# One-hots by single-scalar compares, a first product in whole fp32 and weight parts moved between engines in a two-layer graph network

## The chip, the core and the metric

The kernel runs on one core of a Trainium2 chip. A core has TensorE (matrix products into PSUM), VectorE, ScalarE and GpSimd (elementwise work), and SyncE, whose queue (SP) issues most of the transfers; ScalarE's queue issues some too. The metric is the device time of one execution in microseconds (us): the median of three runs.

## What is computed

`x` has 256 nodes of 512 features, and `src`, `dst` hold 4352 edges. Layer 0 makes an adjacency matrix of zeros and ones out of the edges and sends a linear map through a polynomial of it. Layer 1 is two graph convolutions over the counted edges, with 2048 hidden features, and a norm over groups of 64.

```
h = maximum(layernorm(x), 0)
adj[row, col] = adj[col, row] = 1;  adj = adj + eye;  adj = adj / max(row_sum, 1)
q = h @ W + b
x = x + relu(dw0*q + dw1*adj@q + dw2*adj@adj@q + dw3*adj@adj@adj@q)
h = maximum(layernorm(x), 0)
conv(x, W, b) = segment_sum(x[src] * norm, dst) @ W + b     # norm = dinv[src]*dinv[dst]
z = relu(conv(h, W1, b1));  z = conv(z, W2, b2)
x = x + z / max(norm of each group of 64, 1e-12)
```

All is fp32 to a tolerance that single-pass products don't reach, so most fp32 operands are split into a high part (type fp32r) and a low part (what is left of it), and a product is the sum of three: high by high, high by low, low by high.

## The kernel before

The nodes lie in two tiles of 128 partitions (`t` or `s`, 0 and 1). Every engine has its own list of instructions, written out in program order, and semaphores order the lists among each other; there is no scheduler. An engine that waits holds up all that stands behind in its list.

- **Front.** GpSimd writes `column` (the numbers 0 to 255, each twice) and `row` (L301, L303); VectorE makes the unit matrix `eye` (L518). VectorE then builds one-hots of the edges' ends: the edge numbers, as bf16, are laid out in pairs, and one instruction compares up to two pairs of slots with `column` (L533; a slot is 128 edges, 34 slots in all; ring of 6 pairs). TensorE multiplies the one-hots of source and target, which counts the edges (L814), into `ps_count`. In between VectorE takes the statistics of x (L541), ScalarE normalizes (L394), TensorE transposes (L829), ScalarE writes the high part of the transposed features (L400) and VectorE the low part (L556). TensorE starts with 18 filler products (L804).
- **Weights.** W, W1 and W2 come as nine units of 1 MB through three raw buffers. ScalarE writes each unit's high part in four copies (`wt_hi`, L384), GpSimd the low part in four subtractions (`wt_lo`, L319; one of them on VectorE, L621). A raw buffer is loaded anew when both are done.
- **First product and polynomial.** `q` is 12 split products of 512 columns per node tile, and a split bias (L781, from `q_terms`). TensorE transposes the counts (L841, L845), VectorE makes the adjacency `s_adj` and its row sums (L565), and the polynomial `B` in the adjacency comes out of two products (L862) with parts from ScalarE and VectorE. `b_sum` (L608) is split into `b_hi` (ScalarE, L435) and `b_lo` (VectorE, L612), and B times q goes to `ps_bq`; ScalarE's relu (L444) ends the layer.
- **Second norm.** VectorE and GpSimd add the residual (L669, L357); statistics, a power on GpSimd (L362), scale, shift; ScalarE writes `node_hi` (L457), VectorE `node_lo` (L664). Degrees (`deg`, `dinv`, `deg_root`) are worked out on the side: `dinv_eye` (L617) and a product give the row `dinv_row` (L447), and a split `deg_root` times a split `bias2` starts the last product.
- **Main piece.** TensorE sums over the edges (`ps_agg`), then for 16 blocks `j` of 128 hidden features makes the hidden block (12 products) and two steps later its projection (9 products). ScalarE's relu writes `z_sb` (L475), VectorE `z_hi` and `z_lo` (L705, L707). ScalarE's copies and GpSimd's low parts of the later units run beside it.
- **Tail.** The last products (L997), the norm over groups and the stores.

Of the kernel before, what the change touches and what calls it, by code (L numbers as in the profile page):

```python
# [20 lines left out]
def gnn_block(nc, x, src, dst, w, b, dw, w1, b1, w2, b2, out):  # L52
# [10 lines left out]
    PAIRS = ET // 2  # L63
    assert ET % 2 == 0 and NT == 2
    ONEHOTS = 6
# [7 lines left out]
    WARM_START = 18  # L73
    WARM_NORM = 8, 6


    UNITS = 1 + 2 * UPM
    RAW = 3

    SLOTS = UNITS - 2  # L80
    slot = [u if u < SLOTS else u - SLOTS for u in range(UNITS)]

    with ExitStack() as ctx:
# [3 lines left out]
        def sem(name):  # L87
# [7 lines left out]
        temp = sb("temp", [P, NT, D])  # L95
        feat_hi = sb("feat_hi", [P, DT, N], F32R)
# [6 lines left out]
        onehots = sb("onehots", [P, ONEHOTS, 2, N, 2], BF16)  # L103
# [6 lines left out]

        b_sum = temp[:, 1, :].rearrange("p (t n) -> p t n", n=N)
        s_w1 = work[:, 0, :].rearrange("p (t n) -> p t n", n=N)
        b_hi = sb("b_hi", [P, NT, N], F32R)
        b_lo = sb("b_lo", [P, NT, N], F32R)
        column = sb("column", [P, N, 2], BF16)
        row = sb("row", [P, NT])
        ones_r = sb("ones_r", [P, P], F32R)
        eye = sb("eye", [P, NT, N])
        ident_b = sb("ident_b", [P, P], BF16)

        filler = ones_r[:].bitcast(BF16)
        edge_i = sb("edge_i", [P, 2, ET], I32)
        edge_b = sb("edge_b", [P, PAIRS, 2, 2], BF16)
        ready = sb("ready", [P, 1])

        bias0 = temp[0:1, 0, :]
        bias0_hi = b_hi[0:1].rearrange("p t n -> p (t n)")
        bias0_lo = b_lo[0:1].rearrange("p t n -> p (t n)")

        deg_root_parts = s_adj[0:1].rearrange("p t n -> p (t n)")  # L130
        bias2 = sb("bias2", [1, D])
        bias2_hi = poly_hi[0:1].rearrange("p t n -> p (t n)")
        bias2_lo = poly_lo[0:1].rearrange("p t n -> p (t n)")
# [11 lines left out]
        var_eps2, rstd2, scale2, shift2 = (  # L145
            sb(n, [P, NT]) for n in ("var_eps2", "rstd2", "scale2", "shift2"))
# [7 lines left out]
        dinv = sb("dinv", [P, NT])  # L154
        dinv_eye = work[:, 1, 0:N].rearrange("p (t n) -> p t n", n=P)
        dinv_row = sb("dinv_row", [P, N])

# [3 lines left out]
        floor_scale = sb("floor_scale", [P, NT])  # L161
        deg_root = sb("deg_root", [P, NT])
        root_hi = sb("root_hi", [P, NT], F32R)
        root_lo = sb("root_lo", [P, NT])
        ps = [ctx.enter_context(nc.psum_tensor(f"bank{i}", [P, 512], F32)) for i in range(8)]


# [857 lines left out]
```

## Time and profile before

| | |
|---|---|
| runs | 108.65 us median of 3 (108.58 to 110.26) |
| profiled execution | span 107.2 us, 1599 instructions |
| PE (TensorE) | 88.8 us busy, 83% |
| DVE (VectorE) | 81.5 us, 76% |
| ACT (ScalarE) | 44.1 us, 41% |
| POOL (GpSimd) | 66.4 us, 62% |
| DMA | 10.63 MB, mean 99 GB/s |
| chain that ended last | PE 53%, DVE 32%, POOL 6%, issue 5% |

Times in the rows are us from the span's start. An engine's busy share is a mean over stages with different limits; the chain of waits tells which engine the end hung on at each moment.

### The profile page before, as it was taken

Reading aid. Unit: us, or ns where it says so; the run is one execution under the profiler, and the core shown is the slowest. Engines: PE = TensorE matmul, PEld = TensorE weight load, DVE = VectorE, ACT = ScalarE, POOL = GpSimd, SP = SyncE. Lnnn points to the kernel's source line nnn. Section 1 sums busy time; section 2 is a strip of 40 time slices with the busy share of each in tenths; the row PEclk is TensorE's granted clock in tenths of the full one; section 3 lists DMA queues with packets and bytes.
Section 4 is the critical chain, followed back from the end, with each engine's and each line's share of the span. In section 5 each row is a group of like instructions: output and inputs, shape, how many; then the busy total and the mean of one; then the engine's idle time right before and its main releaser. Section 6 shows DMA issues by size and latency. Waiting matters only on the chain.

```text
span 107.2 us, 1599 instructions
## 1 busy us (share of the span) xinstructions
PE 88.8 (83%) x567; PEld 74.7 (70%) x567; DVE 81.5 (76%) x130; ACT 44.1 (41%) x88; POOL 66.4 (62%) x60
## 2 busy tenths in 40 slices
PE   6869995839999697279999999999999999999000
PEld 4535783426886375166999999999999999999000
DVE  0597999998989997998928999969996222226890
ACT  1603679201959473152566551187411111116500
POOL 7475599993999935990669999899991000000050
PEclk9999999999999999655599999999999999999955
DMA  3699910191018166004600005970000000000014
GB/s 32 151 361 403 387 55 0 21 329 47 0 6 317 71 130 261 0 0 149 251 0 0 0 0 193 309 287 2 0 0 0 6 0 0 0 0 0 0 49 147
DMA packets 6091, 10.63 MB, mean 99 GB/s; under 512 B 690, under 2 KB 1218, under 8 KB 6084
## 3 DMA queue, kind: packets, MB, share of 16 engines
q1 hardware_dynamic: 5794, 10.51, 29.3%
q8 instruction: 4, 0.07, 0.3%
q10 hardware_dynamic: 290, 0.02, 0.2%
q14 instruction: 3, 0.02, 0.1%
HBM read 10.01 MB, written 0.52 MB: 98 GB/s over the span
## 4 chain that ended last, share of the span: by engine, by line
PE 53%; DVE 32%; POOL 6%; issue 5%; ACT 1%; DVEq 0%; POOLq 0%
PE bank L781 49%; DVE onehots L533 12%; POOL column L301 3%; PE bank L997 2%; PE bank L862 2%; DVE b_lo L612 2%; DVE work L617 2%; DVE poly_lo L624 2%; POOL rstd L314 1%; DVE temp L656 1%; DVE temp L759 1%; DVE node_lo L664 1%; DVE scale L645 1%; POOL rstd L362 1%; DVE stats L541 1%
## 5 line engine op out<-in xcount | busy, mean ns | idle before, releaser
L319 POOL TENSOR_TENSOR wt_lo<-raw,wt_hi 128x512 fp32r<-128x512 f32 x35 | 51.1, 1492 | 7.7 <-ACT wt_hi L384 7.7
L384 ACT ACTIVATE wt_hi<-raw 128x512 fp32r<-128x512 f32 x36 | 20.5, 619 | 4.9 <-DMA raw<-in_L_gnn_W 4.9
L705 DVE CAST z_hi<-z_sb 128x256 fp32r<-128x256 f32 x16 | 13.0, 811 | 12.4 <-ACT z_sb L475 12.4
L781 PE MATMUL bank<-feat_hi,wt_hi 128*128 128x256 f32 x64 | 17.7, 303 | 0.0
L781 PE MATMUL bank<-feat_hi,wt_lo 128*128 128x256 f32 x64 | 17.4, 300 | 0.0
L533 DVE TENSOR_TENSOR onehots<-edge_b,column 128x2048 bf16<-128x2048 bf16 (+1 forms) x10 | 16.4, 1691 | 0.2
L475 ACT ACTIVATE z_sb<-bank,bias 128x256 f32<-128x256 f32 x16 | 7.5, 472 | 20.9 <-PE bank L781 20.9
L707 DVE TENSOR_TENSOR z_lo<-z_sb,z_hi 128x256 fp32r<-128x256 f32 x16 | 15.6, 974 | 0.6
L781 PE MATMUL bank<-wt_hi,z_lo 128*128 128x256 f32 (+1 forms) x48 | 15.4, 320 | 0.0
L781 PE MATMUL bank<-wt_hi,z_hi 128*128 128x256 f32 (+1 forms) x48 | 15.3, 319 | 0.0
L781 PE MATMUL bank<-wt_lo,z_hi 128*128 128x256 f32 (+1 forms) x48 | 15.2, 317 | 0.0
L814 PE MATMUL bank<-onehots 128*128 128x256 bf16 x68 | 11.3, 318 | 4.6 <-DVE onehots L533 4.5
L371 POOL TENSOR_TENSOR work<-temp,x_sb 128x256 f32<-128x256 f32 x2 | 1.4, 722 | 21.5 <-DVE temp L759 21.5
L781 PEld LDWEIGHTS bank<-feat_hi,wt_hi 128*128 128x128 f32 x64 | 13.4, 210 | 0.3 <-issue 0.3
L781 PEld LDWEIGHTS bank<-feat_hi,wt_lo 128*128 128x128 f32 x64 | 13.5, 211 | 0.0
L814 PEld LDWEIGHTS bank<-onehots 128*128 128x128 bf16 x68 | 7.0, 111 | 9.3 <-DVE onehots L533 5.1
L781 PE MATMUL bank<-feat_lo,wt_hi 128*128 128x256 f32 x64 | 10.3, 283 | 0.0
L781 PEld LDWEIGHTS bank<-wt_hi,z_hi 128*128 128x128 f32 x48 | 9.1, 190 | 0.8
L781 PEld LDWEIGHTS bank<-wt_hi,z_lo 128*128 128x128 f32 x48 | 9.1, 189 | 0.6
L781 PEld LDWEIGHTS bank<-wt_lo,z_hi 128*128 128x128 f32 x48 | 9.0, 188 | 0.7
L781 PEld LDWEIGHTS bank<-feat_lo,wt_hi 128*128 128x128 f32 x64 | 8.8, 192 | 0.0
L804 PE MATMUL bank<-ones_r 128*128 128x256 bf16 x32 | 5.9, 356 | 1.0 <-DVE ones_r L515 1.0
(138 smaller groups left out, 131.5 us busy)
## 6 DMA issues: line engine op xcount, KB each, us to landing
raw<-in_L_gnn_W SPq DMA_DIRECT2D x9, 1024.0 KB, 6.1
x_sb<-in_x SPq DMA_DIRECT2D x2, 256.0 KB, 4.4
out<-work SPq DMA_DIRECT2D x4, 128.0 KB, 1.8
edge_i<-in_dst ACTq DMA_DIRECT2D x1, 17.0 KB, 1.8
edge_i<-in_src SPq DMA_DIRECT2D x1, 17.0 KB, 2.0
dw_sb<-_L_gnn_diffusion_weights ACTq DMA_DIRECT2D x1, 2.0 KB, 4.2
temp<-in_L_gnn_b ACTq DMA_DIRECT2D x1, 2.0 KB
bias_rows<-in_L_gnn_b SPq DMA_DIRECT2D x1, 8.0 KB, 10.9
```

What stands on the lines that cost most here:

```text
L301: nc.gpsimd.iota(column[:], [[1, N], [0, 2]], base=0, channel_multiplier=0, allow_small_or_imprecise_dtypes=True).then_inc(iota_done, 1)
L319: nc.gpsimd.tensor_tensor(wt_lo[:, slot[u], c, :], raw[:, u % RAW, c, :], wt_hi[:, slot[u], c, :].bitcast(F32), ALU.subtract).then_inc(lo_ ...
L384: nc.scalar.activation(wt_hi[:, slot[u], c, :], raw[:, u % RAW, c, :], ACT.Copy).then_inc(hi_done[u], 1)
L475: nc.scalar.activation(z_sb[:, j % ZR, :], ps_z[j % ZR][:, 0:N], ACT.Relu, bias=bias1[:, j:j + 1]).then_inc(z_done, 1)
L533: nc.vector.tensor_tensor(onehots[:, q % ONEHOTS:q % ONEHOTS + n].rearrange("p q s v e -> p (q s) v e"), edge_b[:, q:q + n].rearrange("p q ...
L612: nc.vector.tensor_tensor(b_lo[:, t, :], b_sum[:, t, :], b_hi[:, t, :].bitcast(F32), ALU.subtract).then_inc(b_lo_done, 1)
L617: nc.vector.tensor_scalar(dinv_eye[:, t, :], ident, dinv[:, t:t + 1], None, ALU.mult).then_inc(dinv_eye_done, 1)
L705: nc.vector.tensor_copy(z_hi[:, j % ZR, :], z_sb[:, j % ZR, :]).then_inc(z_hi_done, 1)
L707: nc.vector.tensor_tensor(z_lo[:, j % ZR, :], z_sb[:, j % ZR, :], z_hi[:, j % ZR, :].bitcast(F32), ALU.subtract).then_inc(z_lo_done, 1)
L781: last = nc.tensor.matmul(bank, stationary, moving, start=start and i == 0, stop=stop and i == len(terms) - 1, skip_group_check=skip_group ...
L804: nc.tensor.matmul(bank[:, 0:N], filler[:, 0:P], filler, start=True, stop=True)
L814: last = nc.tensor.matmul(ps_count[s][:, 0:N], onehots[:, q % ONEHOTS, 0, s * P:(s + 1) * P, e], onehots[:, q % ONEHOTS, 1, :, e], start=q ...
```

## The change

- **One-hots.** One instruction now makes one one-hot of one slot: `column` (256 numbers, bf16) is compared with a per-partition scalar, the slot's edge number as fp32. That is 68 instructions of 128x256 into a ring of 12 slots. The statistics and the shift stand between slots at fixed places, the bias product, the transposes and chunks of the first product behind fixed slots on TensorE.
- **First product.** `feat0` and `W` stay whole fp32: no split, one product per 128 features and node tile (`q_chunk`), and one bias product per tile. W has a raw buffer for itself until the product is done. `deg_root` times `bias2` is whole fp32 too. `b_sum` stays in PSUM.
- **Weights.** W1 and W2 units alternate. GpSimd makes the low parts of the first two units, VectorE those of the other six, two per step of the main piece. GpSimd starts only when all one-hots are made, and takes nothing between the first half of the second unit and the end of the aggregation (`agg_lo_done`).
- **Loads.** Both edge loads go through ScalarE's queue, x and W first through SP's. The third W1/W2 unit waits for the first product, `bias2` for the counts.
- **Second norm.** VectorE adds both residuals; (variance + eps) times degree goes to one power on GpSimd.
- **ScalarE's order.** `dinv_row` and two weight copies now stand ahead of the layer's relu.

```diff
-    GROUPS = [2] * ((PAIRS - 3) // 2) + [1] * (PAIRS - (PAIRS - 3) // 2 * 2)
+    RING = 12
+    UNITS = [k * UPM + i for i in range(UPM) for k in range(2)]
+    POOL_UNITS = 2
+    STATS_AT, SHIFT_AT = (4, 6), 14
+    BIAS_AT, TURN_AT, Q_AT = 3, (18, 20), (28, 31)
...
+            pool.wait_ge(onehot_done, ET)
+            low_part(pool, nc.gpsimd, UNITS[0], 0)
...
+            for c in range(DT - 1, DT):
+                low_part(pool, nc.gpsimd, UNITS[0], c)
+            for c in range(2):
+                low_part(pool, nc.gpsimd, UNITS[1], c)
...
+            pool.wait_ge(agg_lo_done, DT)
+            for c in range(2, DT):
+                low_part(pool, nc.gpsimd, UNITS[1], c)
...
-                nc.vector.tensor_tensor(
-                    onehots[:, q % ONEHOTS:q % ONEHOTS + n].rearrange("p q s v e -> p (q s) v e"),
-                    edge_b[:, q:q + n].rearrange("p q s e -> p (q s) e").unsqueeze(2).broadcast_to(full),
-                    column[:].unsqueeze(1).broadcast_to(full), ALU.is_equal).then_inc(onehot_done, n)
+                nc.vector.tensor_scalar(onehots[:, e % RING, 0, :], column[:], edge_f[:, 0, e:e + 1], None,
+                                        ALU.is_equal)
+                nc.vector.tensor_scalar(onehots[:, e % RING, 1, :], column[:], edge_f[:, 1, e:e + 1], None,
+                                        ALU.is_equal).then_inc(onehot_done, 1)
...
+                i = POOL_UNITS + j // 2
+                if i < len(UNITS):
+                    for c in range(j % 2 * 2, j % 2 * 2 + 2):
+                        low_part(dve, nc.vector, UNITS[i], c)
...
+            def q_chunk(t, c):
+                pe.wait_ge(feat0_done, c // 2 + 1)
+                pe.wait_ge(w_in, 16)
+                product(ps_q[t][:], [(feat0[:, c, t * P:(t + 1) * P], w_sb[:, c, :])],
+                        q_ps_done if c == DT - 1 else None, start=False, stop=c == DT - 1)
...
+                if i == RAW - 1:
...
+                    sp.wait_ge(counted, ET)
+                    sp.dma_start(bias2, b2.rearrange("(o k) -> o k", o=1)).then_inc(bias2_in, 16)
+                    sp.wait_ge(q_ps_done, NT)
+                if i >= RAW:
+                    sp.wait_ge(hi_done[i - RAW], DT)
+                    sp.wait_ge(lo_done[i - RAW], DT)
```

On VectorE, where the one-hots end and the counts are taken over, the list before is:

```order
L533 TENSOR_TENSOR onehots<-edge_b,column 128x2048 x5
L533 TENSOR_TENSOR onehots<-edge_b,column 128x1024 x3
L556 TENSOR_TENSOR feat_lo<-bank,feat_hi 128x512 x2
L561 CAST count_b<-bank 128x256
L565 SCALAR_TENSOR_TENSOR s_adj,row_sum<-bank,eye 128x256 x2
```

The same place in the changed list, from the last two compares on:

```order
L431 TENSOR_SCALAR onehots<-column,edge_f 128x256
L433 TENSOR_SCALAR onehots<-column,edge_f 128x256
L454 CAST ident_b<-eye 128x128
L457 CAST count_b<-bank 128x256
L460 SCALAR_TENSOR_TENSOR s_adj,row_sum<-bank,eye 128x256 x2
```

The low part of the features is gone from between the compares and the counts, and the small cast `ident_b` came there from the start.

On ScalarE, from the degrees to the second norm, the list before (`temp` out of a bank is the layer's relu, `work` of L420 a term of the polynomial, `s_adj` of L451 the row of degree roots):

```order
L431 ACTIVATE deg<-bank 128x1 x2
L384 ACTIVATE wt_hi<-raw 128x512
L435 ACTIVATE b_hi<-temp 128x256 x2
L412 ACTIVATE node_hi<-bank 128x512
L438 ACTIVATE poly_hi<-bias 1x512
L384 ACTIVATE wt_hi<-raw 128x512 x2
L444 ACTIVATE temp<-bank,r_inv 128x512 x2
L447 ACTIVATE dinv_row<-bank 128x256
L384 ACTIVATE wt_hi<-raw 128x512
L451 ACTIVATE s_adj<-bank 1x512
```

And changed:

```order
L353 ACTIVATE deg<-bank 128x1 x2
L313 ACTIVATE wt_hi<-raw 128x512
L357 ACTIVATE b_hi<-bank 128x256 x2
L343 ACTIVATE node_hi<-bank 128x512
L360 ACTIVATE dinv_row<-bank 128x256
L313 ACTIVATE wt_hi<-raw 128x512 x2
L366 ACTIVATE temp<-bank,r_inv 128x512 x2
L369 ACTIVATE root_row<-bank 1x256
```

`dinv_row` moved from behind the relu to ahead of it, and the two weight copies that stood ahead of the relu now stand behind `dinv_row`.

On GpSimd, from the degrees' power to the end, before:

```order
L342 TENSOR_TENSOR dinv<-deg,minus_half 128x2
L345 TENSOR_TENSOR deg_root<-deg,dinv 128x2
L347 CAST root_hi<-deg_root 128x2
L349 TENSOR_TENSOR root_lo<-deg_root,root_hi 128x2
L351 TENSOR_SCALAR floor_scale<-dinv 128x2
L319 TENSOR_TENSOR wt_lo<-raw,wt_hi 128x512 x3
L357 TENSOR_TENSOR x_sb<-temp,x_sb 128x512
L362 TENSOR_TENSOR rstd<-var_eps,minus_half 128x1 x2
L319 TENSOR_TENSOR wt_lo<-raw,wt_hi 128x512 x24
```

And changed:

```order
L277 TENSOR_TENSOR dinv<-deg,minus_half 128x2
L279 TENSOR_TENSOR deg_root<-deg,dinv 128x2
L280 TENSOR_SCALAR floor_scale<-dinv 128x2
L218 TENSOR_TENSOR wt_lo<-raw,wt_hi 128x512 x3
L290 TENSOR_TENSOR scale<-var_deg,minus_half 128x1 x2
L218 TENSOR_TENSOR wt_lo<-raw,wt_hi 128x512 x2
```

Of the 24 low parts behind the two powers two are left, which wait for the aggregation's end; the others stand on VectorE.

## Rows read from the trace of the kernel before

**Rows 1.** Chain of waits, merged: start us, us until the next, engine and line.

```profile
4.95 1.23 DVE onehots L533
6.17 1.21 DVE stats L541 x2
...
16.41 7.35 DVE onehots L533 x4
23.75 1.20 DVE feat_lo L556 x2
...
50.09 47.43 PE bank L781 x336
```

**Rows 2.** Timeline of TensorE, counts: start us, us, line, shapes, [idle before].

```profile
10.12 3.27 PE L814 MATMUL bank<-onehots 128*128 128x256 bf16 x16
...
13.66 1.07 PE L814 MATMUL bank<-onehots 128*128 128x256 bf16 x8
...
23.81 0.63 PE L814 MATMUL bank<-onehots 128*128 128x256 bf16 x4 [1.05 <-DVE onehots L533]
```

**Rows 3.** Chain of waits, ahead of the second norm.

```profile
34.81 1.86 DVE work L617 x2
36.67 0.60 DVE wt_lo L621
37.27 1.67 DVE poly_lo L624
38.94 0.61 DVE x_sb L669
```

**Rows 4.** The page's costliest groups: count, busy us, mean ns, idle before.

```profile
L384 ACT ACTIVATE wt_hi<-raw 128x512 fp32r<-128x512 f32 x36 | 20.5, 619 | 4.9 <-DMA raw<-in_L_gnn_W 4.9
...
L533 DVE TENSOR_TENSOR onehots<-edge_b,column 128x2048 bf16<-128x2048 bf16 (+1 forms) x10 | 16.4, 1691 | 0.2
```

**Rows 5.** Timeline of VectorE: `eye`, one weight low part, one z_lo.

```profile
3.85 0.62 DVE L518 TENSOR_SCALAR eye<-column,row 128x256 f32<-128x256 bf16 x2 [2.88 <-POOL row L303]
...
36.59 0.68 DVE L621 TENSOR_TENSOR wt_lo<-raw,wt_hi 128x512 fp32r<-128x512 f32 x1
...
55.48 0.43 DVE L707 TENSOR_TENSOR z_lo<-z_sb,z_hi 128x256 fp32r<-128x256 f32 x1
```

**Rows 6.** The page's DMA issues: size, median us from issue to landing.

```profile
raw<-in_L_gnn_W SPq DMA_DIRECT2D x9, 1024.0 KB, 6.1
...
dw_sb<-_L_gnn_diffusion_weights ACTq DMA_DIRECT2D x1, 2.0 KB, 4.2
```

**Rows 7.** Timeline of TensorE: split products of q, then fp32 ones of deg_root.

```profile
31.40 1.09 PE L781 MATMUL bank<-wt_hi,feat_lo 128*128 128x512 f32 x4
...
37.37 0.60 PE L901 MATMUL bank<-eye,root_hi 128*1 128x128 f32 x4
```

**Rows 8.** Timelines of VectorE and ScalarE behind the counts.

```profile
27.18 0.97 DVE L580 TENSOR_SCALAR poly_lo<-s_adj,r_lo 128x256 fp32r<-128x256 f32 x2
...
35.46 1.26 ACT L444 ACTIVATE temp<-bank,r_inv 128x512 f32<-128x512 f32 x2 [0.78 <-PE bank L781]
```

**Rows 9.** Timeline of GpSimd in the second norm.

```profile
40.76 0.57 POOL L362 TENSOR_TENSOR rstd<-var_eps,minus_half 128x1 f32<-128x1 f32 x1 [2.36 <-DVE var_eps L638]
...
42.64 5.39 POOL L319 TENSOR_TENSOR wt_lo<-raw,wt_hi 128x512 fp32r<-128x512 f32 x4
```

**Rows 10.** Timeline of VectorE in the second norm.

```profile
42.70 1.23 DVE L645 TENSOR_TENSOR scale<-rstd,dinv 128x1 f32<-128x1 f32 x1 [0.45 <-POOL rstd L362]
...
48.35 0.76 DVE L664 SCALAR_TENSOR_TENSOR node_lo<-temp,node_hi 128x256 fp32r<-128x256 f32 x2
```

**Rows 11.** Windows, TensorE: us, busy us in all, PE's (instructions), granted clock, DMA share, GB/s.

```profile
44.00:46.00 2.00, 0.46 (x2) 0.50 0.00 0
...
52.00:54.00 2.00, 2.00 (x12) 0.54 0.33 122
```

**Rows 12.** Timeline of ScalarE in the main piece, a copy behind a late load.

```profile
69.17 1.15 ACT L384 ACTIVATE wt_hi<-raw 128x512 fp32r<-128x512 f32 x2 [3.83 <-DMA raw<-in_L_gnn_W]
```

More of the change, by code:

```diff
@@ L62, in gnn_block @@
     PER = D // P
-    PAIRS = ET // 2
-    assert ET % 2 == 0 and NT == 2
-    ONEHOTS = 6
-    GROUPS = [2] * ((PAIRS - 3) // 2) + [1] * (PAIRS - (PAIRS - 3) // 2 * 2)
+    assert NT == 2
     HALF = D // 2
+    RING = 12
     ZR = 3
-    AGG_ORDER = *range(1, DT), 0
[L73 to L81, printed above, removed]
+    LAG = 2
+    RAW = 3
+    WARM_START = 18
+    WARM_NORM = 8, 8
+    UNITS = [k * UPM + i for i in range(UPM) for k in range(2)]
+    SLOTS = len(UNITS) - 1
+    place = {u: i for i, u in enumerate(UNITS)}
+    POOL_UNITS = 2
+    STATS_AT, SHIFT_AT = (4, 6), 14
+    BIAS_AT, TURN_AT, Q_AT = 3, (18, 20), (28, 31)
+    AGG_ORDER = *range(1, DT), 0
     with ExitStack() as ctx:
@@ L463, in _ @@
                 nc.scalar.activation(feat_hi[:, c, :], work_feat(c), ACT.Copy).then_inc(agg_hi_done, 1)
-            for c in range(2):
-                split_hi(5, c)
+            for c in range(2, DT):
+                high_part(UNITS[2], c)
             for j in range(HT):
@@ L509, in mine @@
                 return own[0]
-            def after(ins):
-                dve.wait_ge(dve_own, mine(ins))
-            nc.vector.memset(ones_r[:].bitcast(F32), 1.0).then_inc(ones_done, 1)
+            nc.vector.memset(ones, 1.0).then_inc(ones_done, 1)
             dve.wait_ge(iota_done, 2)
             for t in range(NT):
-                nc.vector.tensor_scalar(eye[:, t, :], column[:, :, 0], row[:, t:t + 1], None,
+                nc.vector.tensor_scalar(eye[:, t, :], column[:], row[:, t:t + 1], None,
@@ new lines, in _ @@
+            for e in range(ET):
+                if e in STATS_AT:
+                    t = STATS_AT.index(e)
+                    dve.wait_ge(x_in[t], 16)
+                    n_stats = mine(nc.vector.bn_stats(stats[:, t, :], x_sb[:, t, :]))
+                if e == STATS_AT[-1] + 1:
+                    dve.wait_ge(dve_own, n_stats)
+                    for t in range(NT):
+                        n_aggr = mine(nc.vector.bn_aggr(mean_var[:, t, :], stats[:, t, :]))
+                if e == STATS_AT[-1] + 2:
+                    dve.wait_ge(dve_own, n_aggr)
+                    nc.vector.tensor_scalar(var_eps[:], mean_var[:, :, 1], EPS, None, ALU.add).then_inc(var_done, 1)
+                if e == SHIFT_AT:
+                    dve.wait_ge(rstd_done, 1)
+                    nc.vector.scalar_tensor_tensor(out=shift[:], in0=mean_var[:, :, 0], scalar=-1.0, in1=rstd[:],
+                                                   op0=ALU.mult, op1=ALU.mult).then_inc(shift_done, 1)
+                onehot(e)
@@ L944, in hidden @@
             def hidden(j):
[L945 removed]
+                pe.wait_ge(lo_done[place[j // PER]], DT)
                 pe.wait_ge(z_done, j - ZR + 1)
```

465 lines of the change are left out of this document (179 added, 286 removed).

## Prediction

> **What bounds it now.** I read the chain of waits first. It has three long pieces [rows 1]: VectorE builds one-hots from 4.95 to 23.75 us, the layers' front and the second norm fill 24 to 50 us, and TensorE then works without a break from 50.09 for 47.43 us, to 97.52. What is left, 9.7 us of tail to the span's 107.2, has the same instructions in both kernels. So the question is how early the 47.43 us piece starts, and whether it stays unbroken. I cut the time ahead of it at two marks: the end of the last count matmul, 23.81 + 0.63 = 24.44 us [rows 2], and the start of the sum that makes the second norm's input, 38.94 us [rows 3].
>
> The sum below is made against the profiled execution's span, 107.2 us. The median of the runs is 108.65, 1.45 above it; I take that difference as the same for both kernels.
>
> **The front, to the last count.** Removed: ten compares, 16.4 us in all, at a mean of 1691 ns [rows 4], though the first, which nothing disturbs, takes 1.23 us [rows 1]; GpSimd's low parts ran beside most of the rest. Also removed: two subtractions behind the compares, 1.20 us on the chain [rows 1]. Added: 68 compares of 128x256 with a per-partition scalar. No row shows this form in bf16 on both sides. The nearest is the pair that makes `eye`, the same operation into fp32: 0.62 us for two at about 0.35 each, so a start-to-start of 0.27 us [rows 5]. Two subtractions with fp32 sources that nothing disturbs show the price of an element at the plain rate: 0.68 us for 512, 0.43 for 256 [rows 5], so 0.25 us per 256 and a fixed part of 0.18. `eye` with 0.35 is below that, so it runs at two elements a step: 0.125 us for the elements, and 0.145 fixed in the start-to-start. With contiguous bf16 in and out I take a further halving of the element part: 0.063 + 0.145 = 0.208 us, 14.1 us for 68. The bounds: 0.27 (18.4 us) if the rate stays as in `eye`, below it 0.17 (11.6 us) if the fixed part shrinks, and 0.40 (27 us) at the plain rate.
>
> The Trainium skill, "VectorE: DVE Perf Modes", the perf-mode tier table, gives bf16 tensor_scalar in SBUF four elements a cycle, which is the halving I take; its section on the TRN2 errata speaks against the edit, since every SBUF instruction pays a fixed cost and 68 small ones pay it 68 times. By its 58 cycles plus 64 an estimate is 127 ns each, 8.6 us; by the 150 cycles that it also names, 15.2 us. The fixed part of the `eye` row lies between the two.
>
> The start: the second edge load now stands second in ScalarE's queue, while x goes through SP's. The small load that stood in that place took 4.2 us to land [rows 6], so from an issue near 1.1 us the edges are there at 5.3 us, against a first compare at 4.95 before. VectorE then needs 14.1 us and about 1.9 for the norm's statistics (1.21 [rows 1] and four tiny operations): done at 21.3.
>
> TensorE has its own account. The spacing of its matmuls shows 1.2 GHz up to 13.4 us, whatever the page's clock digits say there: 16 counts take 3.27 us, 0.2 each, and the eight from 13.66 on take 1.07, 0.11 each [rows 2]. An fp32 matmul stands in the trace as two records: two one-row fp32 products of 128 columns make four records in 0.60 us with a last one of 0.27, so 0.11 per record and 0.22 per product [rows 7]; 512 columns are then 0.85 us at 2.4 GHz and 1.7 at 1.2. The bias pair after the fourth slot thus costs 3.4 us, and TensorE comes to the fifth slot at about 10.5 us. Before, the clock rose behind those 16 counts; I take a rise between 13 us, as before, and 16. At 0.43 per slot before and 0.24 after it, with transposes (0.95) and two product chunks (1.7) in between, the last count ends between 21.4 and 22.9. Both engines come out near each other, so the end barely hangs on the compare's fixed cost: **22.1 us, 2.3 earlier.**
>
> **From the last count to the second norm's input.** Before: 38.94 - 24.44 = 14.5 us. The first product is eight fp32 chunks of 0.85, 6.8 us, where 24 split matmuls of 0.23 (four in 1.09 less the end's overlap [rows 7]) took 5.5. Three lie ahead of the transposes, five behind. My walk, in us after the count: chunk and transposes 1.3, the chain of reciprocal and polynomial parts to 3.7 (27.18 + 0.97 - 24.44, as before [rows 8]), first polynomial to 4.3, chunk and degree to 5.6, second polynomial to 6.6, two chunks to 8.35, twelve matmuls of 0.23 to 11.15. Before, ScalarE's relu behind the same product started at 35.46 - 24.44 = 11.0 [rows 8], so nothing is won here: what b_lo saves by reading PSUM, TensorE's chunks take back. Then ScalarE's order counts. The row of inverse roots and two weight copies of 0.6 [rows 4] now stand ahead of relu; the row waits for VectorE's dinv_eye, 1.86 us beside GpSimd [rows 3]. That puts relu at 13.3 and the sum at 14.2, with a little for one GpSimd low part that may overlap it. On VectorE the weight part (0.60) and bias2's low part (1.67) ahead of the sum are gone [rows 3], which is why the later relu does not lose. **0.3 gained**; from 1.0 gained to 0.5 lost if dinv_eye is held longer.
>
> **The second norm.** Before: from 38.94 to the last low part at 48.35 + 0.76 = 49.11, 10.2 us. Four GpSimd low parts from 42.64 on [rows 9] stretch VectorE: a 128x1 product takes 1.23 us [rows 10]. After, GpSimd has only the two powers to do. Walk: sum, statistics and variance 1.8 (38.94 to 40.76); the second sum (0.6) may hold the power, 0.57 alone [rows 9], so it ends at 3.0; second statistics 1.2; second power behind the norm (taken as the sum's 0.6) to 5.2; then 0.1, two halves 0.76 [rows 10], norm 0.6, two halves 0.76: 7.4. **2.8 gained**; 3.6 if the powers are not held, 1.8 if GpSimd's last part runs into it.
>
> **The main piece.** Low parts on VectorE: 0.60 each [rows 3], two per step beside the cast and the subtraction of z, 0.43 at most [rows 5]: 2.1 us of the 3.0 that TensorE takes per step (47.43 over 16). GpSimd is idle, so little of it is stretched. ScalarE copies in order and can stand before a load: the fifth unit waits for the second one's low parts, is issued about 5.6 us into the piece and lands 5.2 to 6.1 later (the median is 6.1 [rows 6]), at about 11. The z copy behind it then comes at 12 and its low part at 13.2; TensorE wants that at 14.5. ScalarE waited 3.83 us for a load before too [rows 12] and TensorE did not stop. I take nothing, and up to 2 us as the bound.
>
> **The clock there.** It was at half from 44 to 46 and back during 52 to 54, with a mean of 0.54 [rows 11]: the piece's first 3.8 us ran at 1.2 GHz, which cost half of that. In the changed kernel TensorE also waits ahead of the piece, so it will start at half speed again and stay there for 3.8 us, as before, to 7. **0.7 lost**, from 0 to 1.6.
>
> **Sum:** -2.3 - 0.3 - 2.8 + 0.7 = -4.7; span 102.5, and 104.0 us for the run.
>
> **Rivals.**
> - *The compares stay at two elements a step.* For it: the only such row is `eye`'s. Against: its output was fp32 and its input strided. VectorE would end at 25.6, the last count at 26.2, 4.1 later than forecast: 108.1, no change. Chance 0.12.
> - *The compares run at the plain rate.* Then 0.40 each, counts to 35, about 117 us: slower. It decides from 0.30 us per compare on, since the time is 104.0 plus 68 times the excess over 0.208. Against it speaks `eye` with its scalar. Chance 0.04.
> - *The clock does not rise in the front*, since the one-row bias product breaks the dense stretch: counts at 0.43 to the end and chunks at 1.7 give 28.4, and with the next stage slowed some 111. Against: counts run densely behind it. Chance 0.03.
> - *The gain is partly given back in the main piece*, by the load order or VectorE's double duty: 1 to 3 us, 105 to 107. Chance 0.10.
>
> **Numbers.** My own case has 0.71 and 102 to 105.8 as its range. The range of 8 in 10 takes in the fourth rival and the edge of the first: 101.6 to 107.6. A measurement of this kernel tells about 2% from no change, so faster is below 106.5: 0.71 and most of the fourth, 0.78. Within 2%: the first and the rest of the fourth, 0.15. Slower: the second and the third, 0.07.
>
> **What would show it.** Compare start-to-start of 0.21; last count near 22; an fp32 chunk in two records of 0.43; relu behind dinv_row and two weight copies, about 13.3 after the count; the 128x1 operations of the second norm back from 1.23 us to the 0.2 of any tiny operation; the main piece at 47.4 to 49 us without a gap on TensorE. Wrong would be: compares over 0.27, a count matmul still 0.21 apart after 17 us, or a TensorE gap in the main piece.

## The result, and the profile after

The changed kernel takes 101.91 us (median of four runs, 101.58 to 102.68) where the kernel before took 109.46 on the same chip: a ratio of 0.9372, with a 95% interval from 0.9309 to 0.9435. The forecast of 104.0 was 2.1 us too high; its range, 101.6 to 107.6, holds the time, and the direction was right. The profiled execution of after has a span of 100.9 us and took 102.68; the other three had spans of 99.8 to 100.3, so the profile shows the longest of the four.

The same marks as ahead of the prediction, in us of the profiled executions. "Count" is the end of the last count matmul, "sum" the start of the sum that makes the second norm's input, "low" the end of the last low part of the norm, "main" the piece from the first hidden product to the last of the stretch that TensorE works through.

| kernel | count | count to sum | sum to low | low to main | main | span | us, median | ratio to before [95%] |
|---|---|---|---|---|---|---|---|---|
| before | 24.44 | 14.50 | 10.17 | 0.98 | 47.43 | 107.2 | 109.46 | 1 |
| forecast | 22.1 | 14.2 | 7.4 | with the clock: 48.1 + 1.0 | | 102.5 | 104.0 | |
| after | 20.99 | 14.22 | 7.22 | 1.44 | 47.30 | 100.9 | 101.91 | 0.9372 [0.9309, 0.9435] |
| strided | 24.82 | 14.12 | 7.22 | 0.79 | 47.00 | 103.7 | 106.14 | 0.9662 [0.9580, 0.9745] |
| bias_late | 22.09 | 14.24 | 7.22 | 1.44 | 47.28 | 102.0 | 103.74 | 0.9439 [0.9372, 0.9506] |
| free_front | 25.93 | 13.77 | 7.22 | 1.57 | 47.02 | 105.2 | 106.52 | 0.9688 [0.9609, 0.9766] |
| free_norm | 21.36 | 14.11 | 9.34 | 1.34 | 47.02 | 102.9 | 104.24 | 0.9487 [0.9413, 0.9561] |
| pool_lows | 20.96 | 14.23 | 7.21 | 1.99 | 47.91 | 102.1 | 103.80 | 0.9520 [0.9458, 0.9582] |
| q_short | 21.43 | 14.04 | 7.21 | 1.44 | 47.31 | 101.1 | 102.57 | 0.9400 [0.9328, 0.9472] |
| b_hold | 24.73 | 14.52 | 6.04 | 1.51 | 54.45 | 111.0 | 112.67 | 1.0303 [1.0197, 1.0410] |
| b_hold_order | 24.45 | 14.52 | 6.05 | 1.43 | 52.76 | 108.9 | 110.65 | 1.0118 [1.0018, 1.0218] |
| relu_first | 21.01 | 11.78 | 7.15 | 1.77 | 47.14 | 98.6 | 100.41 | 0.9207 [0.9148, 0.9265] |
| no_fill | 21.03 | 11.78 | 7.15 | 1.01 | 48.24 | 98.9 | 100.89 | 0.9197 [0.9137, 0.9257] |
| fill_between | 21.08 | 11.79 | 7.15 | 0.78 | 47.12 | 97.6 | 99.39 | 0.9076 [0.9013, 0.9140] |
| fill_only | 21.03 | 14.13 | 7.22 | 1.80 | 47.02 | 100.9 | 102.90 | 0.9506 [0.9455, 0.9557] |

From before to after the marks give -3.45, -0.28, -2.95, +0.46 and -0.13: -6.35 together, where the two spans differ by 6.3. So two places carry the gain, the front with its one-hots and the second norm. In the rows of the kernel before and of its two variants (b_hold, b_hold_order) "sum" is taken from the chain of waits, 0.07 us later than the instruction's own start; in after the two agree.

The page of after: the share of the span by engine on the chain, then two groups (count, busy us, mean ns, idle before).

```profile
PE 72%; DVE 12%; ACT 4%; DMA 3%; issue 3%; POOL 2%; ACTq 0%; DVEq 0%; POOLq 0%
...
L218 DVE TENSOR_TENSOR wt_lo<-raw,wt_hi 128x512 fp32r<-128x512 f32 x24 | 15.4, 685 | 0.0
...
L433 DVE TENSOR_SCALAR onehots<-column,edge_f 128x256 bf16<-128x256 bf16 x34 | 9.2, 272 | 0.0
```

The timeline of VectorE in after, first and last compares (start us, us, line). They start 0.196 us apart (seven from 18.05 to 19.42), where the compares before took 16.4 us in all [rows 4]:

```profile
4.82 0.29 DVE L431 TENSOR_SCALAR onehots<-column,edge_f 128x256 bf16<-128x256 bf16 x1
...
18.05 0.27 DVE L431 TENSOR_SCALAR onehots<-column,edge_f 128x256 bf16<-128x256 bf16 x1
...
19.42 0.27 DVE L433 TENSOR_SCALAR onehots<-column,edge_f 128x256 bf16<-128x256 bf16 x1
```

The timeline of TensorE in the front of after, which answers to [rows 2]: the bias pair takes 1.98 us, the counts behind it run at half speed up to 12.4 us, and a whole-fp32 chunk (two records) stands ahead of the last counts.

```profile
6.85 1.98 PE L659 MATMUL bank<-bias,ones_r 1*128 1x512 f32 x4
8.77 5.49 PE L680 MATMUL bank<-onehots 128*128 128x256 bf16 x30
...
19.53 1.02 PE L659 MATMUL bank<-raw,temp 128*128 128x512 f32 x2
20.39 0.60 PE L680 MATMUL bank<-onehots 128*128 128x256 bf16 x4
```

ScalarE ahead of the sum, with the wait that its order makes (compare [rows 8]):

```profile
33.18 0.39 ACT L360 ACTIVATE dinv_row<-bank 128x256 f32<-128x256 f32 x1 [3.05 <-PE bank L753]
33.46 1.14 ACT L313 ACTIVATE wt_hi<-raw 128x512 fp32r<-128x512 f32 x2
34.50 1.26 ACT L366 ACTIVATE temp<-bank,r_inv 128x512 f32<-128x512 f32 x2
```

VectorE in the second norm. The shift, a 128x1 operation, takes 0.16 us, where [rows 10] show 1.23 for such a one:

```profile
35.21 0.76 DVE L515 TENSOR_TENSOR x_sb<-temp,x_sb 128x512 f32<-128x512 f32 x1 [2.83 <-ACT temp L366]
...
38.21 0.16 DVE L533 SCALAR_TENSOR_TENSOR shift<-mean_var,scale 128x1 f32<-128x1 f32 x1 [0.45 <-POOL scale L290]
...
41.67 0.76 DVE L546 SCALAR_TENSOR_TENSOR node_lo<-temp,node_hi 128x256 fp32r<-128x256 f32 x2
```

The chain of waits into the main piece, and the windows of TensorE around it (us, busy us in all, PE's with its instructions, granted clock, DMA share, GB/s). The chain passes through the first z, but TensorE's stop there is only about 0.1 us (its busy time from 49 to 50 is 0.91); the rest, 41.50 us, is unbroken as in [rows 1]. The clock is at half as in [rows 11]:

```profile
40.90 2.93 PE bank L659 x12
43.87 4.05 PE bank L659 x22
47.94 0.48 ACT z_sb L391
...
49.19 0.44 DVE z_lo L585
49.67 41.50 PE bank L659 x300
```

```profile
36.00:38.00 2.00, 1.95 (x9) 1.00 0.65 251
...
42.00:44.00 2.00, 1.96 (x10) 0.50 0.00 0
44.00:46.00 2.00, 2.00 (x10) 0.50 0.04 8
46.00:48.00 2.00, 2.00 (x17) 0.87 0.00 0
```

### The profile page after: what moved, and what is told of

It reads as the page before. It is cut to its first block, busy times and chain, and to the rows that moved or that the text cites. A ratio compares the mean times of both kernels' runs of the same rounds, so it can differ in the third digit from the quotient of the medians.

```text
span 100.9 us, 1612 instructions
## 1 busy us (share of the span) xinstructions
PE 89.0 (88%) x553; PEld 71.8 (71%) x553; DVE 67.8 (67%) x207; ACT 40.8 (40%) x82; POOL 18.6 (18%) x29
## 4 chain that ended last, share of the span: by engine, by line
PE 72%; DVE 12%; ACT 4%; DMA 3%; issue 3%; POOL 2%; ACTq 0%; DVEq 0%; POOLq 0%
PE bank L659 55%; PE bank L680 11%; DMA edge_i<-in_dst 3%; PE bank L721 2%; PE bank L837 2%; POOL scale L290 2%; DVE work L510 2%; DVE temp L631 1%; ACT wt_hi L313 1%; PE bank L694 1%; DVE s_adj L460 1%; DVE x_sb L515 1%; PE bank L753 1%; DVE z_hi L583 1%; DVE stats L519 1%
## 5 line engine op out<-in xcount | busy, mean ns | idle before, releaser
L313 ACT ACTIVATE wt_hi<-raw 128x512 fp32r<-128x512 f32 x32 | 18.5, 621 | 5.4 <-DMA raw<-in_L_gnn_W 5.4
L659 PE MATMUL bank<-feat_hi,wt_hi 128*128 128x256 f32 x64 | 17.2, 298 | 0.0
L218 DVE TENSOR_TENSOR wt_lo<-raw,wt_hi 128x512 fp32r<-128x512 f32 x24 | 15.4, 685 | 0.0
L583 DVE CAST z_hi<-z_sb 128x256 fp32r<-128x256 f32 x16 | 5.1, 318 | 15.3 <-ACT z_sb L391 15.3
L218 POOL TENSOR_TENSOR wt_lo<-raw,wt_hi 128x512 fp32r<-128x512 f32 x8 | 10.1, 1281 | 17.5 <-DVE onehots L433 9.3
L680 PE MATMUL bank<-onehots 128*128 128x256 bf16 x68 | 11.8, 311 | 0.3 <-DVE onehots L433 0.3
L680 PEld LDWEIGHTS bank<-onehots 128*128 128x128 bf16 x68 | 6.4, 110 | 6.9 <-DVE onehots L433 3.8
L433 DVE TENSOR_SCALAR onehots<-column,edge_f 128x256 bf16<-128x256 bf16 x34 | 9.2, 272 | 0.0
L431 DVE TENSOR_SCALAR onehots<-column,edge_f 128x256 bf16<-128x256 bf16 x34 | 9.2, 271 | 0.0
```

What stands on the lines that cost most here:

```text
L218: engine.tensor_tensor(wt_lo[:, place[u] % SLOTS, c, :], raw[:, place[u] % RAW, c, :], wt_hi[:, place[u] % SLOTS, c, :].bitcast(F32), ALU. ...
L313: nc.scalar.activation(wt_hi[:, place[u] % SLOTS, c, :], raw[:, place[u] % RAW, c, :], ACT.Copy).then_inc(hi_done[place[u]], 1)
L431: nc.vector.tensor_scalar(onehots[:, e % RING, 0, :], column[:], edge_f[:, 0, e:e + 1], None, ALU.is_equal)
L433: nc.vector.tensor_scalar(onehots[:, e % RING, 1, :], column[:], edge_f[:, 1, e:e + 1], None, ALU.is_equal).then_inc(onehot_done, 1)
L583: nc.vector.tensor_copy(z_hi[:, j % ZR, :], z_sb[:, j % ZR, :]).then_inc(z_hi_done, 1)
L659: last = nc.tensor.matmul(bank, stationary, moving, start=start and i == 0, stop=stop and i == len(terms) - 1, skip_group_check=skip_group ...
```

## The experiments

Each verdict goes by the ratio to the kernel before on the same chip, and by the marks of the table.

**1. The rate of the compares (strided).** `column` is laid out with gaps of one element, as in the kernel before; nothing else changes.

```diff
-        column = sb("column", [P, N], BF16)
+        column2 = sb("column2", [P, N, 2], BF16)
+        column = column2[:, :, 0]
```

> The changed kernel with one edit: the numbers 0 to 255 lie in every second place of `column`, as in the kernel before, so a compare reads a strided bf16 source. Theory (the compare takes the four-element rate because both sides are dense bf16): start-to-start rises from 0.196 us to the 0.27 of `eye`, VectorE ends its compares at about 24.7 us where it ended at 19.7, the last count moves from 20.99 to about 25, and the run is 3.5 to 4.5 us longer, 105 to 106.5 us. Rival (the compares are bound by a fixed cost, not by the element rate): start-to-start stays below 0.21 and the time does not move.

The last compare of strided, in the timeline of VectorE; 23 of them start 0.263 us apart:

```profile
17.74 0.35 DVE L432 TENSOR_SCALAR onehots<-column,edge_f 128x256 bf16<-128x256 bf16 x1
...
23.78 0.35 DVE L434 TENSOR_SCALAR onehots<-column,edge_f 128x256 bf16<-128x256 bf16 x1
```

The difference, 0.067 us for 256 elements, is the halving that the prediction took from `eye` (0.063). The Trainium skill, "VectorE: DVE Perf Modes", the perf-mode tier table, gives bf16 tensor_scalar in SBUF four elements a cycle; the two rows agree. Dense numbers alone do not give the short compare: `eye` in after reads the dense `column` too, but writes fp32, and its two instructions still take 0.35 us each and start 0.27 apart. The count ends 3.8 us later, and the time is 3.1% longer (0.9662 over 0.9372). In the profiled execution 1.05 us of the 3.8 come back, most of it because the granted clock was back at 45.2 here, ahead of the main piece at 46.95.

**2. Where the bias pair stands (bias_late).** The one-row fp32 pair moves from the fourth slot to the 23rd.

```diff
-    BIAS_AT, TURN_AT, Q_AT = 3, (18, 20), (28, 31)
+    BIAS_AT, TURN_AT, Q_AT = 22, (18, 20), (28, 31)
```

> The changed kernel with the one-row fp32 bias pair behind slot 22 where it stood behind slot 3. In the changed kernel's trace the clock was up from 5.5 us, fell at 9.0 behind the pair and was back at 12.4. Theory (the one-row pair drops the clock, and the half-speed counts behind it delay the last count): no fall near 9 us, counts 0.11 us apart once it is up, TensorE waits for compares, and the last count hangs on VectorE: about 20.5 against 20.99, so only 0.3 to 0.6 us are won; a fall after the late pair would give that back. Rival (the fall is a matter of when the execution starts, not of the pair): the fall near 9 us is there again.

The window of 10 to 12 us has the clock at full speed in bias_late (first fence) and at half in after (second fence):

```profile
10.00:12.00 2.00, 2.00 (x12) 1.00 1.05 409
```

```profile
10.00:12.00 2.00, 2.00 (x11) 0.50 1.05 407
```

So in these profiles the fall goes with the early pair, as the theory said; there is one profile of bias_late, and the mean clocks of the other runs (0.930 to 0.963 in after, 0.932 to 0.954 here) do not tell the two kernels apart. And yet the late pair wins nothing: the count ends 1.1 us later, where 0.3 to 0.6 earlier was expected, and the time is 0.7% longer, with intervals that overlap. With the pair early, TensorE's slow counts lie beside VectorE's compares, which end at 19.6 either way; late, its 1.9 us stand among the counts that are wanted last.

**3. GpSimd held back in the front (free_front).** The first three low parts no longer wait for the last one-hot.

```diff
-            pool.wait_ge(onehot_done, ET)
-            low_part(pool, nc.gpsimd, UNITS[0], 0)
+            for c in range(DT - 1):
+                low_part(pool, nc.gpsimd, UNITS[0], c)
```

> The changed kernel with the first unit's first three GpSimd low parts free to run as soon as their high parts are there (13.9 to 17.3 us), beside the compares, not held until the last compare. Theory (a compare at this rate and a GpSimd subtraction shut each other out for a whole instruction): compares beside them take 1.2 us and more or wait, VectorE ends 2 to 3 us later than 19.7, the last count moves to 22.5 or later: 1 to 2.5 us longer. Rival (the two share SBUF without loss, as the holding back assumes nothing): the compares stay at 0.196 us and the time is the same to 0.3 us.

Two compares of free_front on VectorE, and GpSimd's row beside them:

```profile
17.97 0.27 DVE L429 TENSOR_SCALAR onehots<-column,edge_f 128x256 bf16<-128x256 bf16 x1
18.16 1.35 DVE L431 TENSOR_SCALAR onehots<-column,edge_f 128x256 bf16<-128x256 bf16 x1
19.44 1.35 DVE L429 TENSOR_SCALAR onehots<-column,edge_f 128x256 bf16<-128x256 bf16 x1
20.71 0.27 DVE L431 TENSOR_SCALAR onehots<-column,edge_f 128x256 bf16<-128x256 bf16 x1
```

```profile
18.08 2.63 POOL L218 TENSOR_TENSOR wt_lo<-raw,wt_hi 128x512 fp32r<-128x512 f32 x2 [2.67 <-ACT wt_hi L311]
```

One compare gets through per GpSimd instruction: it takes 1.35 us instead of 0.27. Three low parts make the one-hots end 3.25 us later (22.94 against 19.69). The last count moves by more, 4.9 us: behind TensorE's two waits of 1.08 us for these compares the granted clock was at half from 21.2 to 24.6. The Trainium skill, "SBUF — State Buffer", section "SBUF: two separate sides", says that the two engines share a port pair under an exclusive lock held for the whole instruction; these rows agree. The time is 3.4% longer than after's.

The kernel before had the same disturbance. Timelines of VectorE and GpSimd there: an undisturbed compare of four slots, then three of two slots each beside three low parts:

```profile
7.77 1.22 DVE L533 TENSOR_TENSOR onehots<-edge_b,column 128x2048 bf16<-128x2048 bf16 x1
...
18.63 5.12 DVE L533 TENSOR_TENSOR onehots<-edge_b,column 128x1024 bf16<-128x1024 bf16 x3
```

```profile
19.81 5.10 POOL L319 TENSOR_TENSOR wt_lo<-raw,wt_hi 128x512 fp32r<-128x512 f32 x3
```

Half the size takes 1.71 us there instead of 1.22 for the whole. Undisturbed, two old compares start 1.135 us apart (9.674 and 10.809), which is 0.28 a slot, where two new compares take 0.39. By an estimate from these rows all 34 slots would take 9.7 us in the old form without GpSimd's low parts, less than the 13.3 of the new. So what the front gained hangs on GpSimd being held back, and not on the new form of the compare being quicker by itself. A run of the old compares with GpSimd held back was not made; in the kernel before, four of the seven low parts beside the compares are W's, which its first product wants and the whole-fp32 one does not.

**4. GpSimd held back in the norm (free_norm).** The wait ahead of the last two low parts of the second unit goes.

```diff
-            pool.wait_ge(agg_lo_done, DT)
```

> The changed kernel without the wait for the aggregation's end: the last two GpSimd low parts of the second unit run directly behind the second norm's two powers (about 40.3 to 42.9 us). Theory (GpSimd's low parts stretch the second norm's VectorE work): shift, norm and the four halves of node_lo stand behind them, the last low part moves from 42.43 to 44 to 45, the run is 1 to 2.5 us longer. Rival (what made the norm shorter is that VectorE does both sums and the power takes the degree in, not the held GpSimd): within 0.3 us.

VectorE in the norm of free_norm, and GpSimd beside it:

```profile
40.59 1.21 DVE L532 SCALAR_TENSOR_TENSOR shift<-mean_var,scale 128x1 f32<-128x1 f32 x1 [0.45 <-POOL scale L290]
41.73 1.83 DVE L545 SCALAR_TENSOR_TENSOR node_lo<-temp,node_hi 128x256 fp32r<-128x256 f32 x2
```

```profile
40.53 2.74 POOL L218 TENSOR_TENSOR wt_lo<-raw,wt_hi 128x512 fp32r<-128x512 f32 x2
```

Two instructions each wait for one of GpSimd's, 1.05 us (1.21 less 0.16) and 1.07 (1.83 less 0.76): together the 2.1 us by which the norm is longer. The span grows by 2.0 us; the median time is 1.2% longer than after's, with intervals that just overlap.

**5. The hold alone, in the kernel before (b_hold, b_hold_order).** Both put the hold ahead of GpSimd's late units; b_hold also takes unit 5 ahead of unit 3 (the two lines with `range`; b_hold_order has the first line alone).

```diff
+            pool.wait_ge(agg_lo_done, DT)
-            for u in (3, 5, 4, *range(6, UNITS)):
+            for u in (5, 3, 4, *range(6, UNITS)):
```

> The kernel before with one edit: GpSimd's six late units of low parts wait for the last aggregation low part of VectorE, and the unit that the main piece reads first is taken first. Theory (GpSimd's 2.5 us subtractions slow VectorE's norm by sharing its access): from the second norm's sum to the last norm low part 10.2 us becomes 7.2 to 7.6, front and work between as before, so 2 to 2.8 us less than the kernel before (about 107 us beside 109.5). Rival (the low parts then come too late for the main piece, which stops on wt_lo): the norm shortens the same, but the main piece grows by 1 to 3 us and the time is 108.5 to 110. Rival (the pow steps of GpSimd, and not the subtractions, hold the norm): norm stays above 9.5, no gain.

> The kernel before with the hold alone: GpSimd's late low parts wait for VectorE's last aggregation low part, in their old order of units (3, 5, 4, ...), which b_hold had changed as well. b_hold shortened the norm (sum to last low part 10.2 to 6.0 us) and lost 7 us in the main piece. Theory (the hold itself is what the main piece cannot pay for while GpSimd makes the low parts: the raw buffers come free some 7 us later): the main piece still grows by 3 us or more, time 108.5 to 112. Rival (it was the changed order that kept the buffer of unit 3 for 5 us longer): the main piece grows by under 2 us, the norm's 3 to 4 us are kept, time 105.5 to 108.

The norm falls by 4.1 us, more than the change gained, and neither kernel gains: the times are 3.0% and 1.2% longer than before's, the second close to the noise (its interval begins at 1.0018). The waits of TensorE in the main piece of b_hold_order, and GpSimd's row:

```profile
PE bank L782 <- POOL wt_lo L319: 4.8, 1, 4.8
```

```profile
49.05 21.30 POOL L319 TENSOR_TENSOR wt_lo<-raw,wt_hi 128x512 fp32r<-128x512 f32 x16 [6.35 <-DVE feat_lo L698]
```

The low parts start at 49.05 instead of 42.64 [rows 9]; the first projection wants unit 5, which stands behind the four parts of unit 3. With unit 5 first (b_hold) the stop moves: the buffer of unit 3 comes free late, and the chain of waits goes through the load into it.

```profile
49.39 10.77 POOL wt_lo L319 x8
60.23 5.41 DMA raw<-in_L_gnn_W
65.92 0.28 issue
66.20 0.61 ACT wt_hi L385
66.81 0.37 ACT z_sb L476
...
67.82 1.38 DVE z_lo L708
69.25 32.00 PE bank L782 x216
```

My theory for b_hold (2 to 2.8 us won) fell: the size of the norm's gain was too small and the price in the main piece was missing. The rival had that price, but at 1 to 3 us where the main piece grew by 7.0. Of the second run's two cases the first holds: the hold cannot be paid for in the old order of units.

**6. The late low parts back on GpSimd (pool_lows).** The changed kernel, with hold and new order of units, but all low parts on GpSimd.

```diff
-    POOL_UNITS = 2
+    POOL_UNITS = 8
+            for u in UNITS[2:]:
+                for c in range(DT):
+                    low_part(pool, nc.gpsimd, u, c)
```

> The changed kernel with all late low parts on GpSimd, behind the last aggregation low part, instead of on VectorE. Theory (moving them to VectorE only makes room, the two holds carry the gain): front and norm as in the changed kernel (last count at 21.0, sum at 35.2, low part at 42.4), main piece 47.3 to 47.8, time 101.5 to 102.8. Rival (GpSimd is too slow for the first units of the main piece, four parts of 1.5 to 2.5 us for some 6 us of TensorE a unit): TensorE waits for wt_lo in the main piece, 1 to 4 us in all, time 103 to 106.

TensorE's waits here in the main piece:

```profile
PE bank L662 <- DVE z_lo L588: 0.9, 1, 0.9
PE bank L662 <- POOL wt_lo L218: 0.6, 1, 0.6
```

The time is 1.6% longer than after's (0.9520 over 0.9372). It lies in the rival's range, but TensorE's wait for low parts is shorter than the rival's 1 us, and the main piece is only 0.1 us above the theory's range: 0.6 us is TensorE's wait for a low part, 0.55 a later start of the main piece (low to main 1.99), where the clock had fallen at 36.7. GpSimd has as many late parts as in b_hold_order (26 against 24), and the main piece grows by 0.6 us instead of 5.3. So the move to VectorE is the smaller part of what makes the hold affordable. The larger part lies in what else differs: W1 and W2 units are loaded, copied and split in turn, as the main piece reads them; half of the first W2 unit is made ahead of the hold; and W has a buffer of its own. I take the order of the units as the main one of these; no run separates them, and unit 5 first in the kernel before (b_hold) did not help.

**7. The price of whole fp32 (q_short).** Two of the eight chunks are left out.

```diff
-            q_chunk(1, 2)
-            q_chunk(1, 3)
```

> The changed kernel without the last two of the eight whole-fp32 chunks of the first product (second row block, chunks 2 and 3 of the sum are left out, so q is incomplete). It prices the chunks that stand between the last product with S and B q. Theory (the fp32 product is nearly free since it fills waits of TensorE): at most 0.5 us from the last count to the sum, time 101.4 to 102. Rival (TensorE is the bound there and each chunk of two 0.43 us passes is on the path): sum 0.9 to 1.7 us earlier, time 100.2 to 101.

Count to sum falls from 14.22 to 14.04 us, and the time does not. The two chunks, 1.73 us of TensorE, lie beside the wait for dinv_eye and dinv_row; they are nearly free in this order of ScalarE. Even the last product of B and q, which stands behind them on TensorE, ends only 0.2 us earlier against the count (11.04 us behind it instead of 11.25).

**8. ScalarE's order (relu_first).** The relu goes ahead of `dinv_row` and the two copies; one low part more waits for the aggregation.

```diff
+            for t in range(NT):
+                act.wait_ge(bq_ps_done, t + 1)
+                nc.scalar.activation(temp[:, t, :], ps_bq[t][:], ACT.Relu,
+                                     scale=r_inv[:, t:t + 1]).then_inc(relu_done, 1)
             act.wait_ge(dinv_ps_done, 1)
             nc.scalar.activation(dinv_row[:], ps_dinv, ACT.Copy).then_inc(dinv_row_done, 1)
             for c in range(1, 3):
                 high_part(UNITS[1], c)
-            for t in range(NT):
-                act.wait_ge(bq_ps_done, t + 1)
-                nc.scalar.activation(temp[:, t, :], ps_bq[t][:], ACT.Relu,
-                                     scale=r_inv[:, t:t + 1]).then_inc(relu_done, 1)
```

> The changed kernel with ScalarE's two relu steps of the first layer ahead of dinv_row and two weight copies, and one more low part of GpSimd behind the aggregation. Theory (ScalarE's wait for dinv's product, 3.05 us, and the two copies lie on the path to the second norm's sum): the relu begins 1.5 to 2.5 us earlier than 34.5, the sum likewise, and the time falls by 1 to 2 us, to 100 to 101. Rival (the sum is earlier, but dinv_row or the copies that now come later stop the aggregation or the shift): sum at 33 to 33.7, last norm low part still 42 or later, time 101.5 to 102.5.

ScalarE in relu_first:

```profile
32.07 1.26 ACT L360 ACTIVATE temp<-bank,r_inv 128x512 f32<-128x512 f32 x2 [1.93 <-PE bank L658]
33.23 0.38 ACT L363 ACTIVATE dinv_row<-bank 128x256 f32<-128x256 f32 x1
```

The relu starts 2.4 us earlier, only 0.3 us of that is lost again behind the norm (low to main 1.77 instead of 1.44), and the time is 1.8% shorter than after's (0.9207 over 0.9372): the change's own order of ScalarE had cost about 2 us.

**9. The clock ahead of the main piece (no_fill, fill_between, fill_only).** In relu_first the second eight filler products run from 36.86 to 38.6 us, from 37.07 on at half clock, while the aggregation's first operand is ready at 36.73. no_fill takes them out of relu_first (`WARM_NORM = 8, 0`). fill_between puts them behind the aggregation's first four products, where TensorE waits for a low part; fill_only does the same in the changed kernel.

```diff
-            keep_warm(ps_z[1], WARM_NORM[1])
...
                     product(ps_agg[c][:, 0:N], [(node_hi[:, s, c * P:(c + 1) * P], m_t[:, s, :])],
                             start=s == 0, stop=False)
+                if s == 0:
+                    keep_warm(ps_z[1], WARM_NORM[1])
```

> relu_first without the second group of eight filler products ahead of the aggregation. In relu_first the fillers run at half clock from 36.9 to 38.6 us while the first half of the norm's high part is ready at 36.73, and TensorE then reaches the last aggregation products late. Theory (the fillers stand on the path and do not keep the clock): the main piece begins 0.5 to 1.1 us earlier than 41.7, time 99.3 to 100. Rival (without them the clock comes back later, inside the main piece): main piece begins 0.5 us earlier or less and runs its first 3 us or more at half clock, time 100.4 to 102.

> relu_first with the same eight fillers behind the first four high products of the aggregation instead of ahead of them. Theory: the fillers now stand where TensorE waits for the first half's low part anyway, the main piece begins 0.3 to 1 us earlier than 41.7 and the clock is back at 40.5 or before, time 99.4 to 100.1. Rival (eight fillers at half clock are 1.7 us, and fill more than the wait): main piece begins at 41.5 or later, time 100.2 to 100.8.

> The changed kernel with one edit: the second eight filler products stand behind the first four high products of the aggregation instead of ahead of them; ScalarE's order is that of the changed kernel. Theory (the half clock around the start of the main piece, 39.7 to 46.5, is what the step on the clock got wrong, and fillers in TensorE's wait for the first low part hold it): gap from the last norm low part to the main piece 1.44 falls to 1.1 or less, first main products at full clock, time 0.6 to 1.2 us shorter, 100.7 to 101.3. Rival (with the second norm's sum at 35.2 TensorE waits too long ahead of the first high products, 38.0 to 38.9, and the clock falls all the same): the fillers run at half clock, the gap stays at 1.3 or more, time 101.5 to 102.5; then fill_between owes its gain to the earlier sum as well.

The windows of TensorE in relu_first, and then in fill_between:

```profile
36.00:38.00 2.00, 2.00 (x12) 0.77 0.63 244
38.00:40.00 2.00, 2.00 (x11) 0.50 0.00 0
```

```profile
36.00:38.00 2.00, 2.00 (x14) 1.00 0.78 302
38.00:40.00 2.00, 2.00 (x16) 1.00 0.00 0
```

no_fill starts the main piece 0.7 us earlier, but its first products run at half clock, so the first z comes at 44.58 as in relu_first (44.70). Then the cast of z meets one of GpSimd's held low parts (1.18 us instead of 0.55), TensorE waits 1.5 us for z_lo instead of 0.9, and the time is relu_first's: the forecast of 99.3 to 100 fell. fill_between keeps the clock from 12.1 to 94.0 us and is the fastest kernel here: 99.39 us, below no_fill by 1.5 us (their runs do not overlap), and 3% below after. This is not the profiled execution alone: in its four runs the mean granted clock is 0.954 to 0.964, in relu_first's 0.919 to 0.948 and in no_fill's 0.929 to 0.941. fill_only wins nothing (0.9506, where after has 0.9372): there TensorE waits 1.24 us ahead of the aggregation, the clock has fallen at 39.2, and the same fillers take 1.93 us instead of 1.05:

```profile
39.23 1.22 PE L659 MATMUL bank<-m_t,node_hi 128*128 128x256 f32 x4 [1.24 <-ACT node_hi L375]
40.25 1.93 PE L666 MATMUL bank<-ones_r 128*128 128x256 bf16 x8
```

So fill_between owes its gain to both edits, and fill_only's rival holds. Why the clock fell at 37.07 in relu_first, with fillers from 36.86 on, and not in fill_between, with products from 36.94 on, the runs do not settle; a difference in what TensorE did before is not in the rows.

## Why the prediction was right, and what it had wrong

**The front, -2.3 forecast, -3.45 measured.** That VectorE gets through its compares earlier was right, and it needs both the rate of the new compares (strided) and GpSimd held back (free_front); the size was not right. The prediction set 14.1 us against the 16.4 of the old compares, though it had noted that the first of them takes 1.23 us undisturbed, at a mean of 1.69: it left open that most of the difference is GpSimd's doing. VectorE ended its compares at 19.69 instead of 21.3: the edges were compared from 4.82 on, not 5.3; 68 starts of 0.196 take 13.3 us, not 14.1; and the statistics took less. That is part of it; the step that failed is TensorE's account: "1.2 GHz up to 13.4 us" was read off the kernel before and carried over, and the bias pair priced at 3.4 us. In the changed kernel the filler products and counts had the clock at full speed from 5.5 us, the pair took 1.98, and only behind it the clock fell. With 1.4 us less for the pair, the last count stood behind VectorE and one chunk at 20.99. The rival in which this pair keeps the clock down for the whole front was half seen: the clock fell there, but came back at 12.4.

**Count to sum, 14.2 forecast, 14.22 measured.** The walk held in its parts: relu at 13.3, measured 13.5 (34.50 less 20.99). It gave the end of the product as 11.15 and put the rest on ScalarE's order; relu_first, where the relu waits for the product alone, starts it at 11.06 (32.07 less 21.01).

**The second norm, 7.4 forecast, 7.22 measured.** That GpSimd's low parts were the cause is shown by free_norm and, in the kernel before, by b_hold_order. The runs split the term: the hold is worth 4.1 us (10.17 to 6.05), and 1.2 go back. Most of that is in two rows of after: VectorE now makes the second residual sum as well (0.68 us), and the first power takes 0.93 us on GpSimd beside it, against 0.57 [rows 9]. The prediction had both parts in its walk.

**The main piece, 0 forecast, -0.13 measured.** Right as a whole. What the step took as harmless is harmless only in this combination: in the kernel before the same hold costs 5.3 us, and in the changed kernel with GpSimd's low parts 0.6. ScalarE's waits for loads (5.4 us in all on the page) stop TensorE nowhere, as forecast.

**The clock, +0.7 forecast, about +0.3 measured** with the main piece's -0.13 (0.46 in the gap). The place was right, the size was not. The piece's first 2.6 us ran at half clock, not 3.8 to 7, and little of that counts: from its start to the first projection it is 6.03 us in before (50.09 to 56.12), 5.80 in after, and 5.51 in fill_between with the clock at full speed throughout, since TensorE then waits 0.9 us for the first z_lo. The prediction halved the slow stretch and left this cap out. The 0.46 is the other part: the last four aggregation products took 1.05 us at half clock, against 0.64 in fill_only behind the clock's return.

Together, in the profiled run: 1.15 us too little for the front, 0.15 for the norm and 0.37 for the clock with the main piece make 1.65; the offset from span to time, 1.78 instead of 1.45, takes 0.3 back. All but one of the runs that list both have an offset of 1.73 to 1.87, so the span of 107.2 cannot belong to the run of 108.65 us that the prediction set it against. The sum leads from 104.0 to 102.68, and the median lies another 0.8 below that run.

## What to carry to other kernels

Price a new instruction beside the nearest row at two layouts: the element part and the fixed part then separate. Price the old instruction at its undisturbed length too: here a few large compares looked slower than many small ones only because another engine stretched them. An engine that shares an access with the critical one should be held back in the critical stretches, but the work that is held must then still be done by the time it is read; the hold alone won the kernel before nothing. Read ScalarE's queue for anything that stands ahead of the step on the path without being wanted by it: here that was 2 us.

## What the runs showed of the hardware that was not expected

- The numbers 0 to 255 as 128x512 bf16, each twice, took GpSimd 2.90 us; as 128x256 once each, 0.36. Strided, with the first layout, shows 2.90 again. Eight times for twice the elements; which part of the pattern costs it was not tried. It held up nothing, since the edges came later.
- In all ten profiles with the one-row fp32 bias pair behind the fourth slot the granted clock fell to half while the pair ran or up to 0.9 us behind it. The one profile with the pair at 15.9 us (bias_late) kept it up to 39.9 us, though its TensorE was busy for only 3.36 of the 5 us from 5 to 10. That the pair is the cause is not shown: in strided the fall came 0.36 us behind the pair's start.
- A VectorE instruction and a GpSimd subtraction can each be the one that is stretched. In free_front GpSimd's subtractions took 1.32 to 1.36 us beside compares that were stretched from 0.27 to 1.35; in the kernel before three of them took 2.26 us each beside 128x2048 compares that took up to 2.30 instead of 1.22, against 1.26 for its shortest. How the two share the loss in the main piece (1.34 and 1.47 in turn in pool_lows) was not tried.
